# Products of a constant tile in TensorE's first three waits of a two-layer transformer kernel

**Trace summary.** The page is one execution under the profiler, slowest core; times in us unless marked ns, Lnnn a source line. Parts: engine busy times, 40 slices in busy tenths (PEclk is TensorE's granted clock), DMA queues, the critical chain, the costliest instruction groups (busy, mean ns, idle before and its releaser), DMA issues.

```text
span 356.0 us, 6738 instructions; the slowest of 8 cores (346.7 to 356.0 us)
## 1 busy us (share of the span) xinstructions
PE 311.5 (88%) x2532; PEld 235.4 (66%) x2532; DVE 213.9 (60%) x447; ACT 164.7 (46%) x316; POOL 116.8 (33%) x211
## 2 busy tenths in 40 slices
PE   0679989899979799898989999989789899898996
PEld 0569879779868787676778888656454344443355
DVE  3844574766558337436665986678757668675023
ACT  2325465446543305335443664324126566576770
POOL 4245530435538234452646533434320000000000
PEclk9989669687876659989999999999999989999998
DMA  6974758551675410343444359950009300000001
GB/s 176 292 186 88 146 110 201 112 103 42 126 176 124 78 41 4 83 112 97 68 118 118 89 164 173 232 163 0 0 8 196 84 0 3 3 0 2 0 2 59
DMA packets 58353, 33.61 MB, mean 94 GB/s; under 512 B 40149, under 2 KB 52058, under 8 KB 57938
## 3 DMA queue, kind: packets, MB, share of 16 engines
q1 hardware_dynamic: 55954, 29.49, 35.5%
q10 hardware_dynamic: 2304, 3.67, 4.6%
q0 software_dynamic: 64, 0.03, 0.1%
HBM read 25.06 MB, written 8.17 MB: 93 GB/s over the span
## 4 chain that ended last, share of the span: by engine, by line
PE 69%; DVE 13%; ACT 7%; issue 5%; DMA 3%; ACTq 2%; POOL 1%; POOLq 0%; DVEq 0%
PE PS L1105 37%; PE PS L1319 6%; PE PS L1277 5%; PE PS L1301 4%; PE PS L1190 4%; PE PS L1163 2%; DVE piece L711 2%; ACTq L995 2%; DVE nmp L883 2%; PE PS L1201 2%; DMA scr_c<-piece 2%; DMA piece<-scr_c 2%; PE PS L1286 1%; DVE piece L823 1%; PE PS L1109 1%
## 5 line engine op out<-in xcount | busy, mean ns | idle before, releaser
L1105 PE MATMUL PS<-xb,piece 128*128 128x512 f32 (+1 forms) x336 | 82.8, 398 | 9.3 <-DVE piece L855 7.2
L1105 PEld LDWEIGHTS PS<-xb,piece 128*128 128x128 f32 x336 | 61.9, 217 | 22.3 <-issue 6.6
L883 DVE TENSOR_REDUCE nmp<-PS 128x1 f32<-128x512 f32 (+1 forms) x96 | 53.5, 596 | 28.8 <-PE PS L1280 26.9
L1076 ACT ACTIVATE piece<-PS 128x1024 f32<-128x1024 f32 (+3 forms) x64 | 42.6, 706 | 18.4 <-PE PS L1304 9.9
L1105 PE MATMUL PS<-piece,piece 128*128 128x512 f32 (+1 forms) x216 | 47.7, 367 | 0.0
L698 POOL TENSOR_TENSOR piece<-piece,piece 128x512 fp32r<-128x512 f32 x20 | 28.8, 1439 | 42.1 <-ACT piece L1042 42.1
L1105 PEld LDWEIGHTS PS<-piece,piece 128*128 128x128 f32 x216 | 36.5, 204 | 5.2 <-issue 0.3
L1301 PE MATMUL PS<-piece,piece 103*128 103x512 bf16 (+3 forms) x128 | 30.1, 311 | 1.7 <-ACT piece L1048 0.9
L1277 PE MATMUL PS<-piece,piece 103*128 103x512 bf16 (+1 forms) x96 | 31.0, 352 | 0.0
L694 POOL TENSOR_TENSOR piece<-piece,piece 128x512 f32<-128x512 f32 x16 | 21.3, 1331 | 26.0 <-DVE piece L858 26.0
L812 DVE TENSOR_REDUCE nm<-PS 128x4 f32<-128x512 f32 x32 | 19.9, 684 | 16.0 <-PE PS L1163 16.0
(11 more groups left out here) (158 smaller groups left out, 525.2 us busy)
## 6 DMA issues: line engine op xcount, KB each, us to landing
piece<-in_w_gate SPq DMA_DIRECT2D x10, 256.0 KB, 3.0
piece<-in_w_up SPq DMA_DIRECT2D x10, 256.0 KB, 4.0
piece<-in_w_down SPq DMA_DIRECT2D x10, 256.0 KB, 4.7
scr_qk<-piece SPq DMA_DIRECT2D x8, 256.0 KB, 2.9
piece<-scr_qk SPq DMA_DIRECT2D x32, 64.0 KB, 2.7
piece<-scr_v SPq DMA_DIRECT2D x8, 256.0 KB, 3.1
piece<-scr_cmb ACTq DMA_DIRECT2D x8, 256.0 KB, 4.0
scr_c<-piece ACTq DMA_DIRECT2D x32, 48.0 KB
```

The source lines that it names most:

```text
L883: V.tensor_reduce(nmp[:, hh, i, part:part + 1], PS[:, BANK[event], 0:a_width(i, part)], AX.X, ALU.max).then_inc(s["a_maxed"], 1)
L1076: A.activation(PT[n % 2][:, 2 * p:2 * p + 2, 0:w], PS[:, 2 * p:2 * p + 2, 0:w], ACT.Exp, scale=SCALE).then_inc(s["p_ready"], 1)
L1105: last = M.matmul(to, left(a, k), right(z, k), start=start and n == 0, stop=stop and n + 1 == len(passes))
```

**Old kernel.**

| what | before |
|---|---|
| median of 3 executions | 355.92 us (355.72 to 356.8) |
| the profiled execution | 357.72 us, span of its slowest core 356.0 us |
| spans of cores 0 to 7 | 349.4, 350.0, 354.8, 353.7, 346.7, 349.9, 354.8, 356.0 us |
| mean granted clock of cores 0 to 7 | 0.931, 0.937, 0.918, 0.918, 0.936, 0.916, 0.913, 0.899 |
| TensorE busy in the span | 311.5 us (88%) |
| first three waits of TensorE | 10.1, 2.1 and 2.5 us |
| granted clock, 8 to 24 us, in windows of 8, 4 and 4 us | 1.00, 1.00, 0.98 |
| granted clock, 24 to 28 and 28 to 32 us | 0.59, 1.00 |
| TensorE's share of the chain that ended last | 69% |

**Task.**

```python
def reference(...):
    x = L0_attn_x
    xn = _layernorm(x, axis=-1)
    # L0_attn_ref: per token, softmax over its 16 heads; L0_ffn_ref: product of gates along the tree's paths
    x = x + _L0_attn_ref(xn, W_qkv, b_qkv, W_out, b_out) + _L0_ffn_ref(xn, Wq, routers, leaf_keys, leaf_values, Wout_w, Wout_b)
    xn = _layernorm(x, axis=-1)
    # L1_attn_ref: causal softmax attention over tokens; L1_ffn_ref: top 2 of 8 experts and shared experts
    x = x + _L1_attn_ref(xn, W_kqv, b_kqv, W_o, b_o) + _L1_ffn_ref(xn, router_w, gate_w, up_w, down_w, ...)
    return x

def _L0_attn_ref(x, W_qkv, b_qkv, W_out, b_out):
    qkv = (jnp.einsum('bsd,de->bse', x, W_qkv) + b_qkv).reshape(B, S, NUM_HEADS, 3 * D_K)
    q, k, v = (qkv[..., :D_K], qkv[..., D_K:2 * D_K], qkv[..., 2 * D_K:])
    attn = softmax(jnp.einsum('bshd,bsgd->bshg', q, k) / np.sqrt(D_K))
    context = jnp.einsum('bshg,bsgd->bshd', attn, v).reshape(B, S, NUM_HEADS * D_K)
    return jnp.einsum('bsd,de->bse', context, W_out) + b_out
```

**Patch.** A function issues products of a tile of ones (128 x 128) by the same tile repeated to 512 columns, into an accumulator bank that a later event overwrites before it is read. It is called three times: sixteen products once the constants are ready, six ahead of the first projection, between its wait for the low parts of x and its wait for the low part of the weights, and eight ahead of the first values, before their waits for the folded weights and the bias.

```diff
             def bias(to, at, n):
                 M.matmul(to, ones_r[:, 0:P], bias_r[:, at:at + n], start=True, stop=False)

+            def keep_busy(bank, times):
+
+                for _ in range(times):
+                    M.matmul(PS[:, bank, :], ones_r[:, :], ones_r[:, :].unsqueeze(1).to_broadcast([P, C // P, P]), start=True, stop=True)
+
             pe.wait_ge(s["consts_ready"], 1)
+            keep_busy(BANKS_ALONE[0], 16)
...
                     pe.wait_ge(s["xlow_ready"], CH * (ch + 1))
                     if n == 0:
+                        keep_busy(BANK[event], 6)
                         pe.wait_ge(s["low_done"], 1)
...
                 elif kind == "vg0":
                     if n == 0:
+                        keep_busy(BANK["turn0", 0, 0], 8)
                         pe.wait_ge(s["low_done"], 2)
                         pe.wait_ge(s["bias_ready"], 16)
```

**Effect.** The kernel now needs 0.59% more time.

| what | before | after |
|---|---|---|
| median of 22 executions each | 355.6 us | 356.56 us |
| ratio after to before, 95% interval | | 1.0059 (1.0037 to 1.0081) |
| the profiled execution, span of its slowest core | 357.72 us, 356.0 us (core 7) | 356.63 us, 354.9 us (core 0) |
| TensorE's products | 2532 | 2562 |
| blocks of instructions on queue q8 | 20 | 21 |

The change made the kernel slower by 0.59%, about 2.1 us (1.3 to 2.9). The ratio compares undisturbed executions only; the medians of all executions lie 0.96 us apart.

What follows compares the result with a forecast made beforehand. Early TensorE waits and the slow products after them were taken to matter; of some 3 us that the clock returns, a net 0 to 0.5 us was expected, forecast as no change, 355.6 us, range 353.3 to 357.4.

Steps and rivals of the forecast that it cites:

- forecast of no change: Whole kernel: time predicted at 355.6 us, with chance 0.41 of landing within 0.3%.
- the first wait: TensorE's 10.1 us wait for the first normalised tile; products ahead of the transposes were to end inside it by 9.8.
- a term of the sum: Six products before the first projection: 1.6 to 2.4 us on the path, 1.6 us given back, sum 0 to +0.8.
- net gain of 0 to 0.5 us: Whole kernel: what was expected to remain of some 3 us that the clock returns.
- some 3 us returned: First projection, and values and queries: time the clock returns, 1.6 us and 1.2 us respectively.
- 1.6 to 2.4 for the six: Ahead of the first projection: six products' cost on the path, 1.6 us at twice 131 ns, 2.4 at twice 199.
- the 1.2 that the scores wait out: Before the scores: TensorE arrives 1.2 us earlier but waits for the stacked operands, which land about 27.61 us.
- the eight gain nothing: Inside the 2.5 us folded-weights wait: values and queries gain 1.2 us, then TensorE waits for the stacked operands.
- faster transposes gain nothing: Before the first projection: shorter transposes gain nothing, since VectorE reaches the low parts of x only at 12.46 us.

**Why the prediction was wrong.**

The prediction was no change, 355.6 us, with a range of 353.3 to 357.4. The median of 356.56 us lies in the range; the forecast of no change fell, since the kernel became 0.59% slower (0.37 to 0.81).

**The main cause is a cost that the prediction put at nothing: thirty more products lengthen TensorE's program past a block of instructions, and that block is loaded at the end, into the last store.** The prediction charged the added products only where they stood in TensorE's way; the sixteen, which end inside the first wait, were to cost nothing. After the change, every core loads 21 blocks where it loaded 20. On core 0 the 21st comes with the last store, which lands 3.4 us after its issue instead of 1.7. From TensorE's last product to the end, a stretch called the tail here, pass 4.32 us in the median of the cores instead of 2.63. That is 1.7 us more, against 2.1 (1.3 to 2.9) lost in all. A kernel with thirty products of 16 columns in the first wait, and nothing else changed, had much the same tail, 4.46 us, with its early stages as before in the median of the cores, and took 1.003 (0.9997 to 1.0064) of the time. A kernel with the sixteen and the eight but not the six had its first transposed maxima only 0.2 us later than before and a tail of 4.52 us, and took 1.0055 (1.0022 to 1.0087): it was slower with hardly any early delay. A kernel with the six and the eight but not the sixteen loaded 20 blocks and had a tail of 2.63 us. The boundary lies between sixteen added products (20 blocks) and twenty-four (21 blocks). Of eight kernels, the three with 21 blocks have a tail of 4.3 to 4.5 us and the five with 20 one of 2.6. How the block holds the store up is inferred, not shown: on core 0 after the change nine packets of the store came late, as many as one of the 16 DMA engines carries of it.

The Trainium skill, "Runtime: NRT & Kernel Launch", section Instruction fetch mechanics, says that instructions come in blocks of 16 KiB by a DMA queue of their own and that the cost of crossing a block's boundary is mostly hidden. The traces agree on the block, one packet of 0.02 MB; the first twenty do not show in the tail, and the one that fell on the last store was not hidden, 1.7 us.

**The second cause is a term of the sum that was mis-sized: the six ahead of the first projection.** That they lie on the path was right: the projection starts at 15.68 us instead of 13.26. The prediction let them give back 1.6 us by a faster projection, for a net cost of 0 to 0.8. With the six alone the projection gained 1.2 us in the median (5.28 to 4.08), and the fold of the weight matrices behind it came 1.4 us later than before (19.90 against 18.46). Taking the six out of the change moves the fold from 19.16 to 17.73 us, 1.4 us again. On core 7 the six ran at a granted clock of 0.50 (2.92 us); on core 0, behind the same wait of 2.5 us, they took 2.05 us, with a granted clock of 1.00 up to 14.3 us. In the change the fold came only 0.7 us later than before, inside the 0 to 0.8, but by luck: the sixteen, which the prediction credited with nothing there, shorten the projection themselves, from 5.28 to 4.63 us when they stand alone.

The net gain of 0 to 0.5 us that was forecast does not follow from the prediction's own terms either: some 3 us returned, less 1.6 to 2.4 for the six and the 1.2 that the scores wait out, is -0.6 to +0.2.

**That the eight gain nothing was right, and the reason given was half of it.** The values took 1.57 us instead of 2.53 in the median (1.57 also with the six alone, without the eight), and the scores then waited for the stacked operands, 0.67 us on core 7. The prediction stopped there. While the scores ran or just behind them, the clock fell in five of eight cores, and the second projection took 4.27 to 4.64 us instead of 3.14. The windows of core 7 and then of core 3 after the change show it (stretch and its length, busy time and instructions of PE, PEld, DVE, ACT and POOL, then the granted clock, 1.00 for 2.4 GHz and 0.5 for 1.2 GHz, the busy share of the DMA engines, GB/s):

```profile
24.00:28.00 4.00, 2.91 (x19) 2.14 (x18) 3.73 (x13) 0.86 (x3) 0.00 (x0) 1.00 0.63 137
28.00:32.00 4.00, 3.33 (x38) 2.87 (x38) 1.52 (x4) 0.75 (x3) 2.77 (x13) 0.79 0.35 39
32.00:36.00 4.00, 4.00 (x29) 4.00 (x29) 2.47 (x7) 1.68 (x7) 2.27 (x5) 0.78 0.21 66
```

```profile
24.00:28.00 4.00, 3.37 (x21) 2.56 (x19) 3.02 (x11) 0.88 (x2) 0.00 (x0) 1.00 0.70 203
28.00:32.00 4.00, 3.47 (x41) 2.84 (x41) 1.93 (x6) 1.61 (x5) 1.98 (x10) 1.00 0.41 60
32.00:36.00 4.00, 4.00 (x36) 4.00 (x34) 3.08 (x8) 2.29 (x8) 3.09 (x7) 1.00 0.43 101
```

Core 7 falls to 0.79 and its second projection takes 4.27 us; core 3 stays at 1.00 and takes 3.14. Before the change it was 3.14 in all eight cores. With the eight alone, values at 1.57 us, the second projection was slow in four cores and the time was 1.0011 (0.9976 to 1.0046): no gain is measured, and in these cores it is given back one stage later. What makes the clock fall there is not settled. After the change core 6 waited 0.37 us for the same operands and its second projection took 3.14 us; with the sixteen alone it was slow in three cores, and with the thirty small products in two.

**That the sixteen end inside the first wait and that faster transposes gain nothing was right.** On core 7 they ran from 3.45 to 8.75 us, the transposes started at 9.99 us (10.09 before), and the low parts of x came at 12.45 us as before. With the sixteen alone the kernel took 0.9988 (0.9952 to 1.0024).

**How the parts add up.** The early delay is 36.64 - 34.89 = 1.75 us at the first transposed maxima, the late store 1.7. Their sum of 3.4 us is more than the 2.1 measured (1.3 to 2.9), so not all of the early delay reached the end. With the early delay alone (the six and the eight, 2.3 us late at the maxima) the kernel took 1.0031 (0.9991 to 1.0072), about 1.1 us, and the thirty small products with the late store alone about as much. So the times of whole kernels do not rank the two; the late store is called the main cause because it adds 1.7 us in the median of the cores at the very end, where nothing follows that could take it back. Where the rest of the early delay goes is not settled: the cores' spans differ by 6.4 us in one execution, at mean granted clocks of 0.915 to 0.934.

**What to carry to other kernels.**

Products that nobody reads are not always free, even inside a wait: they lengthen the engine's program, and here one more block of instructions fell on the last store of the kernel. Count the instruction blocks in the profile before and after a change that only adds instructions, and compare the time from the last product to the end, which is much steadier than the whole span (2.58 to 2.74 us in eight cores here, where the spans ran from 346.7 to 356.0).

Ask on which side of a wait such work stands, and what the stage behind the faster one waits for. Here the six, behind the wait for the low parts of x, cost 1.4 us at the fold; the sixteen, inside an earlier wait, shortened the first projection by 0.65 us; and behind the faster values the scores waited for a transfer.

**What the runs showed of the hardware.**

- A block of instructions is one packet of 0.02 MB and held one DMA engine for 1.1 us. Behind it came nine late packets of the last store, as many as one engine's share, and the store took 3.4 us instead of 1.7. That the two shared an engine is read from that number; the view does not name the engine.
- Behind a wait of 2.5 us six products ran on core 7 at a granted clock of 0.50 (2.92 us, 487 ns each), though sixteen products had run there until 8.75 us; on core 0, behind a wait as long, the same six took 2.05 us.
- After the change the clock fell in five cores during or just behind a stage of TensorE that the timeline shows as busy, the scores' products of 24 rows: on core 7 the granted clock is 1.00 from 28.0 to 30.3 us and 0.50 from 30.3 to 33.7, with the scores from 28.96 to 31.22.
- The Trainium skill, "TensorE: Matmul & The Clock Gate", Part 1, says that the throttled clock is the default and that activity releases it. The durations before the change agree: behind waits of 10.1 and 2.1 us the first projection took 5.28 us in the median, the next such set 3.14. The granted clock of 1.00 that the windows of core 7 before show from 8 to 20 us does not fit its first projection, 199 ns a product where 131 came later, and is not to be relied on there.
